# Second stage of a four-stage block: tokens sorted by expert through DRAM, and 46 tiles in place of all experts for all tokens

### What is the reference?

```python
# x, ctx: (16, 128, 128)
def stage1(c, xn):                       # heads: 16 of width 8
    score = einsum('bhij,bhkj->bhik', k, q) / sqrt(8)
    attn = softmax(score, axis=1)        # across heads
    out = einsum('bhik,bhij->bhjk', attn, v)
    return rearrange(out) @ Wo.T + bo
def stage2(xn):                          # 8 experts, hidden 256
    top_w, top_i = top_k(xn @ gate, 2)
    weights = zeros.at[top_i].set(softmax(top_w))
    h = silu(einsum('ble,neh->blnh', xn, w0)) * einsum('ble,neh->blnh', xn, w1)
    y = einsum('blnh,nhe->blne', h, wo)
    return einsum('blne,bln->ble', y, weights)
x = x + tanh(g0) * stage1(ctx, layernorm(x))
x = x + tanh(g1) * stage2(layernorm(x))
x = x + tanh(g2) * stage3(layernorm(x), ctx)   # second attention
x = x + tanh(g3) * stage4(layernorm(x))        # quantised feed-forward, inner 512
```

### What was edited?

The first attention is computed for four pairs, then for the other four. For each token the two chosen experts are found, the token's rank within each expert is counted with products of 0/1 matrices, and its normalised row is written by an indirect DMA into a DRAM buffer ordered by expert, once for each choice. The buffers are cleared ahead of this by plain DMAs. When a half of four pairs is complete, a table says for each of 23 tiles of 128 rows which expert it belongs to (2,048 rows, padded for each expert to a multiple of 128). Groups of up to four tiles are loaded; a tile is transposed, multiplied by the up weights of its expert, which are addressed through a register, gated, transposed again, multiplied by the down weights and written back over its rows. Indirect DMAs then gather two rows for each token, and VectorE adds them with their weights. The head sums become products with the identity on TensorE. The projections and the gate use fp32 operands directly, without the splits. The late stages get four sets of buffers, two of them in space that earlier stages no longer need. The spare products are gone. The position table is new throughout and not shown.

```diff
+CHUNKS = (4, 4)
+CHUNK_OF = tuple(k for k, n in enumerate(CHUNKS) for _ in range(n))
+SLOTS = P
+ROWS_EACH = max(CHUNKS) * TOK
+TILES_OF = tuple(2 * TOK * n // SLOTS + EXPERTS - 1 for n in CHUNKS)
...
+GROUP = 4
...
+SLOT_OF = (0, 1, 0, 1, 0, 1, 2, 3)
...
+SUM_B = (0, 1)
+PE_SUMS = tuple((c, b) for c in range(PAIRS) for b in range(2) if c < CHUNKS[0] or b in SUM_B)
...
+    def back(self):
+        return Pair(max((c for c in range(self.c) if SLOT_OF[c] == self.slot), default=-1))
...
+        moe = [nc.dram_tensor(f"moe{k}", (MOE_ROWS, P), F32, kind="Internal").ap() for k in range(len(CHUNKS))]
...
         def late_bank(p, b):
+            if p.c == LAST:
+                return ps_d if b else ps_f
+            return (ps_z[:, 0], ps_a, ps_sc[:, 0])[p.slot]
         def unit_bank(p, u):
-            if p.after():
-                return ps_g
-            return (ps_sc[:, 0], ps_sc[:, 1], ps_z[0], ps_z[1])[u]
+            if p.c == LAST:
+                return (ps_f, ps_d)[u % 2]
+            return batch_bank(p, 0)
         def batch_bank(p, b):
-            return (ps_d if b and not p.after() else ps_g)
-        def key_bank(p):
-            return ps_z[0] if p.first else ps_a
-        def value_bank(p):
-            return ps_z[1] if p.first else ps_a
-        def tile_banks(p):
-            return (ps_z[0], ps_z[1]) if p.after() else (ps_z[0], ps_z[1], ps_sc[:, 0], ps_sc[:, 1])
-        def tile_bank(p, k):
-            return tile_banks(p)[k % len(tile_banks(p))]
+            if p.c == LAST:
+                return ps_a if b else ps_z[:, 0]
+            return (ps_z[:, 1], ps_g, ps_sc[:, 1])[p.slot]
...
+        def score_banks(p, u):
+            return ps_z if p.chunk == 0 and u % 2 else ps_sc
+        def sum_space(p):
+            return ps_g[:, 3 * P:4 * P] if p.chunk else ps_d[:, 0:P]
+        def tile_bank(t):
+            if t < TILES_OF[0]:
+                return ps_z[:, t % 2]
+            return (ps_sc[:, 0], ps_sc[:, 1], ps_f[:])[(t - TILES_OF[0]) % 3]
...
+                        sp.dma_start(rows[:, at:at + size], tree[:].rearrange("p u h k -> p (u h k)")[:, 0:size]).then_inc(cleared[k], 16)
...
+                if g := group_due(now, "sp.t_load"):
+                    k = g.chunk
+                    sp.wait_ge(s_table, 11 * (k + 1))
+                    _, froms = nc.values_load_multi_w_load_instructions(
+                        tile_rows[0:1, k, g.start:g.start + g.size], engines=(mybir.EngineType.SP,), min_val=0,
+                        max_val=MOE_ROWS - SLOTS, skip_runtime_bounds_check_because="the tables are clamped by construction")
+                    tile_froms[g.g] = froms
+                    if g.opens_chunk:
+                        for c in range(chunk_pairs(k) - 2, chunk_pairs(k)):
+                            sp.wait_ge(*sent_all(Pair(c)))
+                    wait(sp, s_txt, g.g - 1)
+                    for i in range(g.size):
+                        sp.dma_start(xg[:, g.slot, i], moe[k][bass.ds(froms[i], SLOTS), :]).then_inc(tile_in[g.slot], 16)
+                if g := group_due(now, "sp.t_store"):
+                    sp.wait_ge(s_tos, g.g + 1)
+                    for i in range(g.size):
+                        sp.dma_start(moe[g.chunk][bass.ds(tile_froms[g.g][i], SLOTS), :],
+                                     og[:, g.slot, i * P:(i + 1) * P]).then_inc(tile_out[g.slot], 16)
...
+                if p := due(now, "pool.send"):
+                    pool.wait_ge(s_place, p.count(4, 4))
+                    if p.place == 0:
+                        pool.wait_ge(cleared[p.chunk], 16 * CLEARS)
+                    for n in range(4):
+                        pool.indirect_dma_start(moe[p.chunk], bass.IndirectOffsetOnAxis(places[:, p.c, n:n + 1], 0),
+                                                m_xn[:, p.c % 2, n // 2], None).then_inc(sent[p.chunk][p.c % 2], 16)
+                if p := due(now, "pool.get"):
+                    if p.place == 0:
+                        for n in range(2):
+                            pool.wait_ge(tile_out[n], 16 * by_slot(p.chunk, n))
+                    wait(pool, s_y, p.before(2).count(4, 4))
+                    for n in range(4):
+                        pool.indirect_dma_start(yg[:, p.c % 2, n], None, moe[p.chunk],
+                                                bass.IndirectOffsetOnAxis(places[:, p.c, n:n + 1], 0)).then_inc(got[p.c % 2], 16)
...
+                    act.activation(xgt[:, g.slot, 0:g.size * P], ps_d[:, 0:g.size * P], ACT.Copy).then_inc(s_txs, 1)
...
+                    act.activation(t_tanh[:, t % 2], tile_bank(t)[:, 0:HID], ACT.Tanh, scale=0.5).then_inc(s_tt, 1)
...
+                    act.activation(t_ht[:, t % 2], tile_bank(t)[:, 0:HID], ACT.Copy).then_inc(s_ths, 1)
...
+                    act.activation(og[:, g.slot, 0:g.size * P], ps_d[:, 0:g.size * P], ACT.Copy).then_inc(s_tos, 1)
...
+                        for h in range(HEADS):
+                            last = pe.matmul(sum_space(p), ident[:], attn[:, p.c % 2, b, h], start=(h == 0), stop=(h == HEADS - 1))
+                        last.then_inc(s_psum, 1)
...
+                    pe.matmul(ps_g[:, at:at + 2 * EXPERTS], earlier[:], chosen[:].rearrange("p b n -> p (b n)"), start=True, stop=False)
+                    last = pe.matmul(ps_g[:, at:at + 2 * EXPERTS], all_bf[:], history[:, p.chunk, 2 * p.place:2 * p.place + 2].rearrange("p b n -> p (b n)"),
+                                     start=False, stop=True)
...
+                    if t == g.first_tile:
+                        pe.wait_ge(s_table, 11 * (g.chunk + 1))
+                        _, tile_from_cols[g.g] = nc.values_load_multi_w_load_instructions(
+                            tile_cols[0:1, g.chunk, g.start:g.start + g.size], engines=(mybir.EngineType.PE,), min_val=0,
+                            max_val=(EXPERTS - 1) * HID, skip_runtime_bounds_check_because="the tables are clamped by construction")
...
+                    pe.matmul(tile_bank(t), xgt[:, g.slot, i * P:(i + 1) * P], w01[:, :, bass.ds(tile_from_cols[g.g][i], HID)],
+                              start=True, stop=True).then_inc(s_tup, 1)
...
+                        last = pe.transpose(tile_bank(t)[:, n * P:(n + 1) * P], t_h[:, t % 3, n * P:(n + 1) * P], ident[:])
...
+                        last = pe.matmul(ps_d[:, i * P:(i + 1) * P], t_ht[:, t % 2, n * P:(n + 1) * P],
+                                         wdn[:, bass.ds(tile_from_cols[g.g][i] + n * P, P)], start=(n == 0), stop=(n == TPE - 1))
...
+                    pe.matmul(ps_a[:, 0:TOK], wqkv_raw[:, 1], ct_in[:, p.c % 2], start=True, stop=True).then_inc(s_proj[0], 1)
...
+                    pe.matmul(ps_a[:, 0:TOK], wqkv_raw[:, 0], a_x[:], start=True, stop=True).then_inc(s_proj[1], 1)
...
+                            dve.reciprocal(head_inv[:, u % 2], sum_space(p)[:, at:at + HALF]).then_inc(s_hinv, 1)
...
+                if at := tile_due(now, "dve.t_u"):
+                    t, g = at
+                    dve.wait_ge(s_tt, t + 1)
+                    wait(dve, s_th, t - 1)
+                    dve.scalar_tensor_tensor(t_u[:, t % 2], t_tanh[:, t % 2], 1.0, tile_bank(t)[:, 0:HID], ALU.add,
+                                             ALU.mult).then_inc(s_tu, 1)
+                if at := tile_due(now, "dve.t_h"):
+                    t, g = at
+                    dve.wait_ge(s_tu, t + 1)
+                    wait(dve, s_tht, t - 2)
+                    dve.tensor_tensor(t_h[:, t % 3], t_u[:, t % 2], tile_bank(t)[:, HID:2 * HID],
+                                      ALU.mult).then_inc(s_th, 1)
...
+                if p := due(now, "dve.y"):
+                    dve.wait_ge(got[p.c % 2], 64 * (p.c // 2 + 1))
+                    for j in range(2):
                         for b in range(2):
+                            if j:
+                                dve.wait_ge(s_y, p.count(4, b + 1))
+                            dve.scalar_tensor_tensor(y(p)[:, b], yg[:, p.c % 2, 2 * b + j], tprob[:, p.c, b, j:j + 1], y(p)[:, b],
                                                      ALU.mult, ALU.add).then_inc(s_y, 1)
...
+                if p := due(now, "dve.place"):
+                    dve.wait_ge(s_rank, p.count(1, 1))
+                    at = TOK + 2 * EXPERTS
+                    dve.tensor_tensor(place_of[:], ps_g[:, at:at + 2 * EXPERTS].rearrange("p (b n) -> p b n", b=2),
+                                      expert_row[:].unsqueeze(1).to_broadcast([P, 2, EXPERTS]), ALU.add).then_inc(s_place, 1)
+                    dve.wait_ge(s_place, p.count(4, 1))
+                    dve.tensor_tensor(place_eq[:], top_eq[:], place_of[:].unsqueeze(2).to_broadcast([P, 2, 2, EXPERTS]),
+                                      ALU.mult).then_inc(s_place, 1)
+                    dve.wait_ge(s_place, p.count(4, 2))
+                    dve.tensor_reduce(place_sum[:], place_eq[:], AX.X, ALU.add).then_inc(s_place, 1)
+                    dve.wait_ge(s_place, p.count(4, 3))
```

(112 more changed lines are left out.)

1236 lines of the change are left out of this document (584 added, 652 removed), and 192 rows, old and new, of the table WHEN.

### What did one profiled run look like?

How to read it: one execution, slowest core, us unless ns; L and a number is a source line. 1 busy time by engine, 2 the same in 40 slices (tenths; PEclk the granted TensorE clock), 3 DMA queues, 4 the chain that set the end, 5 groups by cost and what they waited for, 6 DMA issues and landing times. The chain is left out here.

```text
span 386.0 us, 10331 instructions
## 1 busy us (share of the span) xinstructions
PE 323.0 (84%) x3342; PEld 286.9 (74%) x3342; DVE 326.2 (85%) x992; ACT 248.3 (64%) x701; POOL 268.1 (69%) x312
## 2 busy tenths in 40 slices
PE   4363479898899899878997999989989997998675
PEld 3363358797799788767996888879878896996452
DVE  3669787899879899999998799999999878878545
ACT  3263255555756787667885596789577855874664
POOL 4367897998986689887896589779986692342110
PEclk9998698999999899999998799999999999999889
DMA  5952613203300312033011031033010100010000
GB/s 153 325 159 64 202 40 104 65 11 102 105 22 1 110 49 79 30 105 115 3 55 36 17 102 42 3 106 117 2 54 3 31 2 14 3 30 14 0 17 14
DMA packets 34421, 24.15 MB, mean 63 GB/s; under 512 B 3616, under 2 KB 32064, under 8 KB 34368
## 3 DMA queue, kind: packets, MB, share of 16 engines
q1 hardware_dynamic: 33648, 23.30, 20.4%
q10 hardware_dynamic: 720, 0.20, 0.2%
HBM read 16.15 MB, written 7.34 MB: 61 GB/s over the span
## 5 line engine op out<-in xcount | busy, mean ns | idle before, releaser
L1156 PE MATMUL ps_z<-m_xhi,w_hi 128*128 128x256 f32 x240 | 75.3, 314 | 8.3 <-DVE m_h L1627 3.6
L924 POOL TENSOR_TENSOR attn<-attn,head_inv 128x1024 f32<-128x1024 f32 x32 | 75.8, 2372 | 5.1 <-DVE head_inv L1602 5.0
L1419 PE MATMUL ps_d<-wdn,m_h 128*128 128x128 f32 x512 | 70.4, 281 | 5.7 <-DVE y L1651 4.5
L1419 PEld LDWEIGHTS ps_d<-wdn,m_h 128*128 128x128 f32 x512 | 62.6, 192 | 9.3 <-issue 4.9
L1158 PE MATMUL ps_z<-m_xlo,w_hi 128*128 128x256 f32 x240 | 69.1, 288 | 0.0
L1157 PE MATMUL ps_z<-m_xhi,w_lo 128*128 128x256 f32 x240 | 69.1, 288 | 0.0
L1012 ACT ACTIVATE m_tanh<-ps_z 128x256 f32<-128x256 f32 x120 | 45.8, 383 | 23.1 <-PE ps_z L1158 22.6
L1156 PEld LDWEIGHTS ps_z<-m_xhi,w_hi 128*128 128x128 f32 x240 | 46.8, 195 | 15.0 <-issue 7.0
L877 POOL TENSOR_TENSOR m_h<-m_u,m_z 128x256 f32<-128x256 f32 x56 | 42.0, 755 | 22.3 <-DVE m_u L1619 21.1
L1619 DVE SCALAR_TENSOR_TENSOR m_u<-m_tanh,ps_z 128x256 f32<-128x256 f32 x120 | 48.3, 412 | 4.4 <-ACT m_tanh L1012 3.5
L917 POOL TENSOR_TENSOR tree<-tree 128x256 f32<-128x256 f32 (+2 forms) x90 | 45.6, 506 | 7.1
(11 more groups left out here) (299 smaller groups left out, 825.6 us busy)
## 6 DMA issues: line engine op xcount, KB each, us to landing
rows_dram<-qk_parts SPq DMA_DIRECT2D x16, 192.0 KB, 2.6
k_rows<-rows_dram SPq DMA_DIRECT2D x16, 192.0 KB
q_rows<-rows_dram SPq DMA_DIRECT2D x16, 192.0 KB
w_raw<-in_w SPq DMA_DIRECT2D x2, 1024.0 KB, 8.0
rows_dram<-qk_parts SPq DMA_DIRECT2D x16, 128.0 KB, 2.5
x_in<-in_x SPq DMA_DIRECT2D x8, 128.0 KB, 2.3
ct_in<-in_ctx_t SPq DMA_DIRECT2D x8, 128.0 KB, 2.5
rows_dram<-qk_parts SPq DMA_DIRECT2D x16, 64.0 KB, 1.8
```

Of the source, the lines that this page charges most:

```text
L924: pool.tensor_tensor(e, e, head_inv[:, u % 2].unsqueeze(1).to_broadcast([P, HEADS, HALF]), ALU.mult).then_inc(s_attn, 1)
L1156: pe.matmul(dst, hi_w, hi_x, start=start, stop=False)
L1419: last = pe.matmul(ps_d[:, b * P:(b + 1) * P], m_h[:, m % 4, b * P:(b + 1) * P], wdn[:, m], start=(k == 0), stop=(k == TPE - 1))
```

### What were the times without the change?

| | before |
|---|---|
| median of 3 runs | 392.94 us (392.08 to 395.78) |
| span of the profiled execution | 386.0 us |
| VectorE (DVE) busy | 326.2 us, 85%, 992 instructions |
| TensorE (PE) busy | 323.0 us, 84%, 3342 instructions |
| GpSimd (POOL) busy | 268.1 us, 69%, 312 instructions |
| ScalarE (ACT) busy | 248.3 us, 64%, 701 instructions |

### What was expected?

The prediction took VectorE, close to full in the steady state, as the bound: 277 us busy plus 95 us idle gives 372 us of span, plus 7 us from span to median gives 379 us, range 360 to 405.

### What happened to the run time?

The kernel now needs 10.6% more time.

The changed kernel took 432.9 us (median; 429.99 to 436.29) beside 392.6 us for the kernel before on the same chip: a ratio of 1.106, with a 95% interval of 1.099 to 1.113. It is slower by 41 us.

A forecast was written before the change was run, and what follows sets the result against it.

The forecast's parts named there:

- VectorE is close to full, so what it loses there shortens the run: Steady state, 145 to 190 us: VectorE busy 42.9 of 45 us, so work taken from it can shorten the run.
- 49 us of lost VectorE work: Whole run: VectorE falls from 326 to about 277 us busy, expert work removed less tiles, weighted sums and routing added.
- its last term: End of the sum: the median exceeds the profiled span by 7 us, added to 372 us of span.
- VectorE's idle time goes from 60 to 95 us: Whole run: less overlap of pairs, waits for half the pairs and late pairs alone raise VectorE's idle time to 95 us.
- The trips to DRAM cost about 10 us, at the last half: Scatter, load, store and gather each cost at least a 2.6 us DRAM store, about 10 us at the last half.
- Several us of GpSimd on each indirect transfer, as the way to end slower (409 us): GpSimd's queue: slow indirect transfers expose another 30 us, ending near 409 us; slower by over 1% was given 0.28.
- VectorE is busy 277 us: Whole run: 326 us less expert work, plus 38 us of tiles, 11 of weighted sums and 15 of routing.
- TensorE drops most of the expert products: TensorE: loses most expert products, among them 70 us of down projections, and takes on head sums of 70 us at most.
- The order: First four pairs have attention alone, tiles wait for half the pairs, four late pairs run alone; so not all 49 us return.

### Why was the prediction wrong?

The prediction gave 379 us, faster by 3.5%; the kernel took 432.9 us, slower by 10.6%, and above the range of 360 to 405 us.

**The main cause: the expert work that the change saves was hardly on the path that set the end, and the steps that it adds are.** With all expert work of the kernel before left out, it took 376.8 us in place of 391.2: 14 us, and as far as these runs show that is the most that doing less expert work could save in the old order (26 us, if spare products hold TensorE's clock). Against it stand three terms, each from a kernel with one thing less:

| term | from which two measurements | us |
|---|---|---|
| all expert work of the kernel before taken out | ratio 1 to 0.965 | -14 |
| the rest of the new frame: late stages behind the attention, head sums on TensorE, four buffer sets | 0.965 to 0.980 | +6 |
| ranks, places, tables, clears, scatters, gathers and their waits | 0.980 to 1.062 | +32 |
| 46 tiles | 1.062 to 1.106 | +17 |
| sum | 1 to 1.106 | +41 |

The third term is 28 us and the second 10 where the median of all executions of the kernel without tiles and routing is taken. The terms are what each part was worth along this one order of leaving out, each good to between 3 and 6 us, so that the second is not clear of the error.

Point by point:

- *VectorE is close to full, so what it loses there shortens the run.* This is the step that failed. From 145 to 190 us VectorE was busy 42.9 of 45 us before the change, but that was not the same as being what the end waited for. The kernel before without its experts lost 76 us of VectorE's busy time (326.2 to 250.4), 93 us of TensorE's and 59 us of GpSimd's, and 14 us of time; in its trace, of 373.4 us, VectorE's idle time is 123 in place of 60 us. The busy times of that kernel:

```profile
PE 230.2 (62%) x2060; PEld 182.9 (49%) x2062; DVE 250.4 (67%) x710; ACT 182.7 (49%) x481; POOL 208.8 (56%) x238
```

  The prediction counted 49 us of lost VectorE work and gave back 35 us of idle time for the new order, a sum in which the gain stood at its full price and only the loss was estimated. Of its last term, 7 us from span to median, nothing was left: 433.5 us of span beside a median of 432.9.

- *VectorE's idle time goes from 60 to 95 us.* This term was mis-sized by 37 us: it rose to 132 us, and the timelines show where. The last attention output comes at 320 us before, with late stages run beside the attention since 92 us, and 66 us are left to the end. After the change the attention, alone, ends at 241 us, 79 us earlier; but then 192 us are left. What lies between is read on GpSimd, whose small f_rs instruction opens the late stages. First the kernel after (start, length, engine, line, instruction, in brackets the idle time ahead and what ended it):

```profile
251.99 1.03 POOL L934 DMA_INDIRECT moe<-m_xn,places  x1 [7.78 <-DVE places L1714]
...
255.96 0.95 POOL L934 DMA_INDIRECT moe<-m_xn,places  x1 [0.30 <-issue]
268.11 0.98 POOL L943 DMA_INDIRECT yg<-moe,places  x1 [11.19 <-DMA moe<-og]
...
281.90 0.95 POOL L943 DMA_INDIRECT yg<-moe,places  x1 [0.30 <-issue]
282.86 0.74 POOL L916 TENSOR_TENSOR f_rs<-f_rs,minus_half 128x2 f32<-128x2 f32 x1
```

  then the kernel after without tiles, and last without routing, scatters and gathers too (an execution of 388.1 us, 5 above the time by its ratio):

```profile
241.47 1.03 POOL L901 DMA_INDIRECT moe<-m_xn,places  x1 [7.05 <-DVE places L1683]
...
245.34 0.96 POOL L901 DMA_INDIRECT moe<-m_xn,places  x1 [0.30 <-issue]
246.60 0.99 POOL L910 DMA_INDIRECT yg<-moe,places  x1 [0.30 <-issue]
...
260.45 0.94 POOL L910 DMA_INDIRECT yg<-moe,places  x1 [0.30 <-issue]
261.40 0.73 POOL L883 TENSOR_TENSOR f_rs<-f_rs,minus_half 128x2 f32<-128x2 f32 x1
```

```profile
236.73 0.73 POOL L876 TENSOR_TENSOR f_rs<-f_rs,minus_half 128x2 f32<-128x2 f32 x1 [7.46 <-DVE f_rs L1467]
```

  From f_rs to the end of the span there are 151, 151 and 150 us in the three (433.5 - 282.9, 412.7 - 261.4, 386.4 - 236.7). So in these traces what tiles and routing cost lies ahead of f_rs. Routing moves it by 24.7 us: the last attention output comes 5 us later (226 to 231 us), the places and scatters of the last pair stand behind it, and twelve gathers in a row, 15 us, stand ahead of f_rs. Not all of these twelve are needed for it: VectorE has done what f_rs waits for at 277.0 us in the kernel after and at 255.0 without tiles, and f_rs starts 6 us later, behind gathers for other pairs. Tiles move it by 21.5 us more: the attention ends 10 us later (241 us), and the gathers wait 11 us for stored tiles of the first half. The tiles of the second half, stored at 333 us, do not show in the length of what follows f_rs. That they cost nothing is not shown by it: in the 66 us behind f_rs TensorE was granted 0.95 with tiles (283 to 349 us) and 0.71 without (261 to 327 us), so that the lower clock may hide what they cost.

- *The trips to DRAM cost about 10 us, at the last half.* It put each trip at 2.6 us or more; a tile's load landed in 1.9 us, its store in 1.6 and a scatter in 2.4 (medians). The loss was larger and stood in another place. The last half's trips run beside late stages of the first half. It is the hand-over at the end of the attention that stands open: from the last attention output to f_rs 42 us pass after the change, 31 without tiles, 11 without routing as well, so that the trips with the waits before and behind them hold up 31 us there.

- *Several us of GpSimd on each indirect transfer, as the way to end slower (409 us).* The direction was right and the mechanism was not. A scatter takes 0.99 us of GpSimd and a gather 0.96 us, with 0.3 us between two. All 64 together are 62 us on an engine that was freed of 89 us of additions, as the kernel with the additions put back shows (40.5 + 48.2 us). What the timelines show as a cost is the wait for places and stored tiles ahead of the transfers, and where they stand in GpSimd's queue: f_rs, 0.74 us long, waits 6 us behind gathers that it does not need.

- *VectorE is busy 277 us.* It was busy 302. The counts were right: the tiles' gating took 418 ns and the weighted sum 345 ns, against 412 and 342 before. The routing, put at 15 us, was 20 (265.2 to 245.3 us of VectorE where it is left out). The missing 25 us are mostly small instructions that grew: by the timeline, instructions over 0.1 us above the shortest of their own line and shape carry 35 us in all, against 11 us before. An estimate of busy time from counts leaves that out.

- *TensorE drops most of the expert products.* Its busy time stayed at 323 us: 71 us of head sums came, as estimated, the records of the tiles' fp32 up products took 621 to 650 ns each, and the clock fell from 0.960 to 0.855. But what was tried of this cost little: with 14 of the 16 heads left out of the head sums, 62 us of products, the kernel was 3 us faster, within the error and at a lower clock (0.816), and with the clock of the last 81 us lifted from 0.64 to 0.94 by spare products it was 7 us faster.

- *The order.* The prediction named it (attention alone for the first four pairs, late pairs with nothing beside them) and it was worth about 12 us: without the tiles, 414.7 to 403.1 us for the same instructions with half of the late stages put back beside the attention.

What stays open: how the 28 to 32 us split between the wait for places, the scatters and the gathers, since one kernel removed all at once and the split above is read from the timelines; and whether the 12 us of the order are part of them or come on top, as the two were not tried together. In the kernels without tiles or experts the granted clock fell to between 0.69 and 0.75, so that their times hold some of that loss; 11 us of it were measured for the kernel before without experts, and not for the others. And where spare products held that kernel's clock, TensorE was again busy 89 of 100 us in the steady state, so that a pace set by TensorE's own queue is not ruled out there: the 26 us are what the experts' work on the other three engines was worth beside a full TensorE.

### What carries over to other kernels?

A busy share of 95% in the steady state does not price the work that is taken from the engine: ask what one kernel with that work left out altogether would take, since in the same order that is the ceiling of a change that only does less of it (here 14 us, or 26 with the clock held, for 76 us of VectorE's work). A stage that must wait for a whole half of the batch can break an overlap that the sum of busy times does not show; write down when the last producer ends and when the first consumer can begin, with the hand-over's transfers in the order of the queue that issues them, before any engine's total. And where a change moves work off an engine, look at that part alone: the head sums on TensorE were worth 46 us inside a change that lost 41.

### What did the runs show of the hardware?

A VectorE instruction of two elements a partition can last as long as the GpSimd instructions beside it. The timeline of the kernel after, from two places (start, length, engine, line, instruction):

```profile
101.36 4.65 POOL L981 TENSOR_TENSOR attn<-attn,head_inv 128x1024 f32<-128x1024 f32 x2
101.42 4.60 DVE L1519 SCALAR_TENSOR_TENSOR a_rs<-a_mv,a_rs 128x2 f32<-128x2 f32 x1 [0.79 <-POOL a_rs L916]
```

```profile
135.18 0.69 POOL L916 TENSOR_TENSOR a_rs<-a_rs,minus_half 128x2 f32<-128x2 f32 x1
135.25 5.89 DVE L1519 SCALAR_TENSOR_TENSOR m_rs<-m_mv,m_rs 128x2 f32<-128x2 f32 x1 [0.87 <-POOL m_rs L916]
135.84 2.33 POOL L981 TENSOR_TENSOR attn<-attn,head_inv 128x1024 f32<-128x1024 f32 x1
138.13 0.66 POOL L924 TENSOR_TENSOR qk_parts<-qk_rest,qk_parts 128x256 bf16<-128x256 f32 x1
138.76 2.35 POOL L981 TENSOR_TENSOR attn<-attn,head_inv 128x1024 f32<-128x1024 f32 x1
```

Each began while a GpSimd instruction ran. The first ends with the two GpSimd products beside it (106.02 and 106.01 us), the second with the last of the four instructions (141.14 and 141.11). Both take two SBUF inputs; in the kernel before the same m_rs instruction took 153 ns on the mean, and 0.16 us where it began 0.05 us ahead of such a product:

```profile
53.86 0.16 DVE L1474 SCALAR_TENSOR_TENSOR m_rs<-m_mv,m_rs 128x2 f32<-128x2 f32 x1
53.91 2.35 POOL L924 TENSOR_TENSOR attn<-attn,head_inv 128x1024 f32<-128x1024 f32 x1
```

Since the next normalisation waits for it, such an instruction delays more than its own engine: behind the second, ScalarE's normalisation had stood idle for 6.47 us. The Trainium skill, "GPSIMD Engine Reference", section "8. Key points", says that GpSimd shares its SBUF interfaces with VectorE, in contention with VectorE instructions that have two SBUF inputs; these rows agree with that. No run here took the GpSimd products away alone, so it is read from the times and not tested.

In the kernel before, TensorE's granted clock followed the work that was taken away and put back: 0.98 from 100 to 200 us with the expert products, 0.64 without them, 0.98 with 80 spare products for each pair in their place. 0.98 is close to its level of 2.4 GHz; 0.64 is a mean over stretches at that level and at 1.2 GHz. The spares, whose results nothing uses, made the kernel 11 us faster (376.8 to 365.3 us).

An indirect transfer of one row for each partition occupies GpSimd for 0.94 to 1.07 us, then 0.3 us pass before the next; the last scatter, of 64 KB, landed 2.22 us after its issue, beside 1.8 us for a plain store of 64 KB in the kernel before. The Trainium skill, "DMA: Bandwidth & Descriptors", section "Anatomy of one DMA — SWDGE (gpsimd) path", puts a fixed part of about 2.0 us on a transfer issued by GpSimd; the 2.22 us here, which hold the moving of the data too, agree.
